# Moving W2 block loads from the end of a second product into the next first product

### Which function is being tuned?

```python
def ffn(x):            # Wq1, Wq2 = quantize(W1), quantize(W2); 1024 -> 4096 -> 1024
    h = relu(einsum('bsd,fd->bsf', x, Wq1) + b1)
    return einsum('bsf,df->bsd', h, Wq2) + b2

x = x + 0.5 * ffn(layernorm(x))
x = x + causal_attention(layernorm(x), w_q, w_k, w_v)
x = x + 0.5 * ffn(layernorm(x))      # x: [16, 2048, 1024] f32
```

### Which lines change?

Before, `ffn2` of an FA asked for the next block after each of its seven products, so the last three of these calls loaded blocks 0 to 2 of the following FB during the end of the second product. Now the FA stops after four, and `ffn1` of the FB issues those three loads, one after P3 of each of the groups q = 2, 3 and 4. Block 2 of an FA, which the attention before it loaded at its end, is now loaded in that FA's `ffn1`, after P3 of group q = 2. The first pass (FA 1) already issued its three blocks in `ffn1`, after P3 of q = 1, 2 and 3; that stays as it was.

```diff
@@ ffn1 of sync_prog
                     for i in range(2):
                         e.wait_ge(dTB[i], 32)
                     load_entry(q - 1)
+                if name == "P3" and kind == "FB" and c + 1 < NU and 2 <= q <= 4:
+                    load_entry(ENTRY[kind, c] + q - 2)
+                if name == "P3" and kind == "FA" and c > 1 and q == 2:
+                    load_entry(ENTRY[kind, c] + 2)
@@ attention of sync_prog
                     else:
                         e.wait_ge(fullY[last[0]], last[1])
-                        load_entry(ENTRY["AT", c] + 4)
@@ ffn2 of sync_prog
                 e.wait_ge(full[b1], u1)
-                if kind == "FA" or name not in ("A22", "S4"):
+                if kind == "FA" and q < 4 or kind == "FB" and name not in ("A22", "S4"):
                     load_entry(ENTRY[kind, c] + q + 3)
```

### What did one profiled run look like?

One profiled execution on the slowest core, in us unless ns is written; L12 is line 12 of the kernel. 1 busy time (PEld: TensorE's weight loads), 2 busy tenths in 40 slices (PEclk: granted clock), 3 DMA queues, 4 the chain that ended last, 5 costly groups with the idle time before them and its releaser, 6 DMA issues.

```text
span 2220.0 us, 40359 instructions; the slowest of 8 cores (2205.3 to 2220.0 us)
## 1 busy us (share of the span) xinstructions
PE 2116.7 (95%) x13666; PEld 1306.7 (59%) x13666; DVE 1299.3 (59%) x2086; ACT 649.9 (29%) x1481; POOL 224.7 (10%) x108
## 2 busy tenths in 40 slices
PE   0899899999999999999999999999999999999999
PEld 0444475746675475844758457664858458574484
DVE  2687764747755565645656467565756467473453
ACT  5872240403231241402314033222404024130240
POOL 2006710002000110001100021001100011000100
PEclk9999999999999999999999999999999999999999
DMA  9999576765656545663355646555555725563133
GB/s 318 317 191 267 163 198 175 163 198 140 179 162 177 178 113 174 163 200 114 105 174 168 204 143 176 172 171 173 160 165 167 230 82 151 184 174 133 39 101 114
DMA packets 181029, 376.09 MB, mean 169 GB/s; under 512 B 16800, under 2 KB 121376, under 8 KB 160544
## 3 DMA queue, kind: packets, MB, share of 16 engines
q1 hardware_dynamic: 179440, 364.97, 55.2%
q0 software_dynamic: 528, 6.29, 2.1%
q10 hardware_dynamic: 864, 2.24, 0.4%
HBM read 325.21 MB, written 56.62 MB: 172 GB/s over the span
## 4 chain that ended last, share of the span: by engine, by line
PE 88%; DMA 5%; DVE 2%; issue 1%; SPq 1%; ACT 1%; DVEq 0%; ACTq 0%
PE pA L899 23%; PE pA L814 22%; PE pY L899 9%; PE pY L814 9%; PE pA L930 5%; PE pA L916 5%; PE pY L946 4%; PE pY L980 3%; PE pA L980 2%; PE pA L790 2%; DMA big<-w1t 1%; PE pA L773 1%; PE pA L866 1%; DMA rg<-w1b 1%; SPq L512 1%
## 5 line engine op out<-in xcount | busy, mean ns | idle before, releaser
L899 PE MATMUL pA<-big,hb 128*128 128x512 fp8e4 x2400 | 525.5, 379 | 0.0
L1490 ACT ACTIVATE s<-pA,b_sb 128x256 f32<-128x256 f32 x720 | 301.6, 470 | 672.9 <-PE pA L814 667.6
L899 PEld LDWEIGHTS pA<-big,hb 128*128 128x128 bf16 x2400 | 234.6, 98 | 277.2 <-issue 0.5
L1221 DVE TENSOR_TENSOR hb<-pY,s 128x512 bf16<-128x512 f32 x240 | 165.3, 689 | 196.7 <-ACT s L1490 88.0
L814 PE MATMUL pA<-rg 128*128 128x256 f16 x1920 | 232.8, 273 | 8.1 <-DMA rg<-w1q 5.0
L814 PEld LDWEIGHTS pA<-rg 128*128 128x128 fp8e4 x1920 | 185.9, 98 | 38.8 <-issue 12.6
L814 PE MATMUL pA<-big,rg 128*128 128x256 f16 x1536 | 180.2, 272 | 6.9 <-DMA rg<-w1b 4.1
L1607 POOL TENSOR_TENSOR big<-big,b2h 128x1024 f32<-128x1024 f32 x32 | 75.5, 2362 | 941.4 <-DVE xm L1065 930.8
L814 PEld LDWEIGHTS pA<-big,rg 128*128 128x128 fp8e4 x1536 | 149.0, 98 | 29.6 <-issue 10.9
L1436 ACT ACTIVATE lnv<-mv,eps_t 128x1 f32<-128x1 f32 x96 | 28.2, 294 | 468.0 <-DVE mv L1040 468.0
L814 PE MATMUL pA<-xa,rg 128*128 128x256 f16 x1344 | 158.8, 274 | 5.5 <-DMA xa<-lnx 3.1
(11 more groups left out here) (142 smaller groups left out, 2406.2 us busy)
## 6 DMA issues: line engine op xcount, KB each, us to landing
big<-w2s SPq DMA_DIRECT2D x105, 1024.0 KB, 5.7
rg<-w1b SPq DMA_DIRECT2D x360, 128.0 KB, 3.6
rg<-w1q SPq DMA_DIRECT2D x120, 384.0 KB, 3.9
big<-w2t SPq DMA_DIRECT2D x16, 1024.0 KB, 10.5
rg<-w1q SPq DMA_DIRECT2D x120, 128.0 KB, 2.6
lnx<-ym SPq DMA_DIRECT2D x56, 256.0 KB, 2.2
big<-wv_d SPq DMA_DIRECT2D x14, 1024.0 KB, 6.4
big<-w1t SPq DMA_DIRECT2D x12, 1024.0 KB, 26.0
```

The lines of the kernel that those rows point to most:

```text
L899: m = e.matmul(ps[b][:], lhs[:, fc, :], W2S_(n % 3, fc), start=(fc == 0 and name in OPENS), stop=(fc == 15), skip_group_check=True)
L1221: e.tensor_tensor(h, ps[b][:].rearrange("p (s t) -> p s t", s=2), extra, ALU.add).then_inc(free[b], 1)
L1490: m = e.activation(dst[:, s], pA[b][:, s * 256:(s + 1) * 256], func, bias=b1_sb[:, fc:fc + 1])
```

### How fast was the old version?

| what | value |
|---|---|
| median of 3 runs | 2218.55 us (2214.86 to 2581.55) |
| the profiled execution | 2221.55 us, span of its slowest core 2220.0 us |
| spans of the 8 cores | 2205.3 to 2220.0 us, granted clock 0.996 to 0.998 |
| TensorE busy | 2116.7 us, 95% of the span |
| VectorE, ScalarE busy | 59%, 29% |
| W2 blocks (big<-w2s) | 105 loads of 1024 KB, 5.7 us from issue to landing (median) |
| W1 (rg<-w1b) | 360 loads of 128 KB, 3.6 us |
| W1 (rg<-w1q) | 120 loads of 384 KB, 3.9 us, and 120 of 128 KB, 2.6 us |

### Did it help?

Change in run time: +0.56%.

The changed kernel is slower by half a per cent: the ratio of its time to that of the kernel before is 1.0056, with a 95% interval of 1.0038 to 1.0075. That is 0.0056 x 2218 = 12.4 us. Its four runs took 2227.52, 2234.72, 2369.7 and 2474.22 us; the last two were disturbed, with a lower clock on one half of the chip, and the comparison leaves them out. The profiled execution is the one of 2234.72 us, the longer of the two that count.

A forecast was written before the change was run, and what follows sets the result against it. The prediction took TensorE, busy for 95% of the span, to set the end. It added 24 us for seven passes with three loads and subtracted 5 us of gain: 2218.5 + 24 - 5 = 2238 us, range 2212 to 2262 us.

The forecast's parts named there:

- The main cause: In the FB first products, three W2 blocks meet DMA engines already 71% busy streaming W1; claimed cost 24 us over seven passes.
- Reading it off the first pass: First pass, three W2 loads in the same groups: two 384 KB loads took 10.41 and 11.58 us, TensorE waited 5.0 us.
- The size per pass: In each of seven passes that get three loads: half to two thirds of the first pass's cost, 3.5 us, 24 in all.
- The gain: At the start of first products: small W1 loads no longer wait behind W2 blocks, giving back about 5 us at most.
- The single blocks: In the other six passes, one load each: it should fit into the slack and cost nothing.
- The way to the other side: In first products: 384 KB loads still land within 8.5 us, no new wait arises, 5 us are gained, for 2213 us.
- The clock term: In the first pass: the second wait came with a granted clock of 0.78, worth perhaps 1.5 us more by estimate.

### Why the prediction held

The forecast was 2238 us, slower by 19; measured was slower by 12.4 us (ratio 1.0056, interval 1.0038 to 1.0075), within the forecast range of 2212 to 2262.

- **The main cause, as forecast.** The change puts a 1 MB W2 block into each of three successive groups of seven first products, those of the second feed-forwards (FB). There the DMA engines already worked 71% of the time, mostly for W1, and the blocks took them to 92 to 97% for about 18 us (first of these passes, slowest core). The 384 KB W1 load issued right behind each block then took up to 12.6 us on the slowest core, with 8.4 us of slack, and TensorE waited: the waits for it grew from 5.0 to 21.4 us, 15.7 of them in these passes. With an eighth of the bytes in the same loads the waits in these passes were gone and the ratio fell to 0.9993 (0.9984 to 1.0003); with the blocks in every second group it was 1.0001 (0.9992 to 1.0011). It builds up along the three: 7 of the 48 waits on the eight cores came behind the first block of a pass, 23 behind the second, 18 behind the third.
- **Reading it off the first pass.** The prediction took the cost from the first pass, where the kernel before has three such loads, each one group earlier. The kind of wait, the piece and the slack (8.5 us forecast, 9.99 - 1.58 = 8.4 measured) came out as read there.
- **The size per pass was too large.** The step "3.5 us for each of the seven passes, 24 us" measured about 14 us: 0.0056 + 0.0007 of 2218, from the changed kernel to the one with an eighth of the bytes, or 2 us per pass. The 3.5 us came from one core, the slowest: its waits for this load in the first pass were 5.0 us, on the mean of the eight cores 3.0. In the profiled executions the seven first products took 373.2 us on every core with an eighth of the bytes; changed they took 393.1 on the slowest core, 2.8 us more per pass, and 382.5 on the mean, 1.3 more. The passes are not alike either. On the mean of the cores the first of the seven grew by 3.0 us against the kernel before, from 53.9 to 56.9, the six others by 0.05 to 1.6. That the cores start the first one within 7 us of each other, and drift apart afterwards, may be why; no run varied that, and none tells a core's own queue from the traffic of the other cores.
- **The gain was too large.** The step "it can give back about 5 us" took the waits for the small W1 load (128 KB) on the slowest core of one execution, 5.3 us. One of the five, 1.1 us, lies in the first pass, which the change leaves as it was, so 4.1 us could be gained there. The mean of the cores was 1.9 us in the passes that the change touches, and the kernel with an eighth of the bytes, in which those waits are gone at no cost, gained 1.6 us, with an interval that includes zero. The two errors have opposite signs, so 24 - 5 = 19 came nearer to 14 - 1.6 = 12.4 than its terms were; that much is luck.
- **The single blocks cost next to nothing, as forecast.** The six first feed-forwards (FA) with one block each kept 53.26 us for their first product on most cores. With these single blocks alone, 4 of the 48 such passes had a wait for the 384 KB load, 0.35 to 0.78 us.
- **The way to the other side** was that the 384 KB loads land within their slack. They didn't with three blocks in three successive groups. With a group between them nearly all did, and even then the time was that of the kernel before (1.0001), not 5 us below it.
- **The clock term.** The prediction gave 1.5 us by estimate to the lower clock after the long wait in the first pass, and spread a share of it over all seven passes. There it fits: the two groups of eight matmuls after that wait took 1.86 and 1.83 us in the kernel before, in place of 1.04, so 1.6 us. In the worst pass of the changed kernel a wait of 3.34 us was followed by a granted clock of 0.53 over 6 us; that pass grew by 6.0 us with 4.6 us of waits for the 384 KB load, and 1.5 us of waits for the 128 KB load taken away, which leaves about 2.9 us for the lower clock (6.0 - 4.6 + 1.5). But only 4 of the 48 waits in the seven passes were followed by such a stretch. On the mean of the cores the first products grew by 6.6 us: 7.0 of new waits, less 1.9 of old ones, and 1.5 that is left for the clock and the rest.

The order matters beside the amount. With the blocks in the same three groups but issued behind the 384 KB load, its waits fell from 6.96 to 0.19 us per core, and the ratio to 1.0019 (1.0009 to 1.0028); a 128 KB load issued some 5 us after a block was then late instead, for 1.30 us of waits per core. The Trainium skill, in "DMA: Bandwidth & Descriptors", section "Queues, rings and completion order", says that on each DMA engine the descriptors of one issuing engine's queue are consumed in the order of its ring. The traces agree: which piece is late follows the order of issue, 6.96 us of waits for the 384 KB load with the block ahead of it against 0.19 us with the block behind.

### What carries over to other kernels?

Before a load is moved off a place where it delays something small, look at the DMA share where it is to go, over as many groups as it will be repeated, and at the slack of the load that will stand right behind it. One 1 MB block in a first product, with DMA engines that the W1 stream kept 71% busy, was nearly free here; three in three successive groups were not, and one group between them was enough to bring the time back to that of the kernel before. The share warns, but the landing time against the slack decides: 6.9 to 8.3 us against 8.4 cost nothing, 10.0 to 11.8 us cost a wait each. Judge by the waits and not by the median time to landing, which moved from 3.9 to 4.3 us while single loads took 12.6.

### What did the runs show that was not expected?

With the blocks in every second group, a DMA share of 0.85 to 0.94 over six successive windows of 6 us, and 0.95 to 0.97 in single ones with 276 to 303 GB/s, came without any wait of TensorE for a load in the first of the seven passes on core 3. Early waits of up to 5.3 us on one core were worth some 1.6 us in the time, with an interval that includes zero; the cores' waits of this kind differ, from 0 to 5.3 us, and the slowest core is not the same in every run.
